# A graph mask turned by TensorE: four packed byte columns in place of sixteen bf16 blocks

## The chip, the cores and the metric

One core of a Trainium2 chip runs the whole program. The metric is the device time of one execution in microseconds, as the median of several runs.

## What is computed

Sixteen graphs of 512 nodes, with features `x` (16, 512, 256) in fp32 and adjacency `adj` (16, 512, 512) in int32 (mostly zero, the diagonal always one). Each graph goes through three attention layers, all with a mask from `adj`:

```
h = max(layernorm(x), 0)
mask = (adj > 0) | eye
h = elu(gat(h, mask, W1, 4 heads))        # softmax over the source nodes (axis 1)
h = gat(h, mask, W2, 1 head)
x = x + h
h = max(layernorm(x), 0);  Wh = h @ W
e = leaky(s_i[:, :, None] + s_j[:, None, :]);  e = where(adj > 0, e, -9e15)
attention = softmax(e, axis=1);  x = x + leaky(attention @ Wh)
```

The first two layers sum over the mask's rows, the third over its columns. So the third layer needs the mask turned (transposed), and the number of entries in each of its rows, to know the empty ones.

## The kernel before

**Stages.** `steps` runs one step per graph with four graphs in flight: `after` (t+1) is loaded and normalised, `front` (t) goes through layer 1, `back` (t-1) through layer 2 and the projection of layer 3, `tail` (t-2) through the weights of layer 3, and `late` (t-3) through its sums and the output. Each engine has its instructions written out by hand in one order (`step` in the blocks of sync, gpsimd, scalar, vector and tensor), and nothing reorders them: a waiting instruction holds up all that stands behind it on its engine. Engines meet at semaphores. All values are tiles of 128 partitions; 512 nodes are NC = 4 chunks of 128.

**PSUM.** The eight banks are four rings of two (`Ring`): TURN for transposes, PROJ for projections, SUMS for the weighted sums, ROWS for rows spread over the partitions. A ring numbers its uses in order; use n waits until use n-2 has been freed.

**The mask.** VectorE makes `mask` (two slots, bf16, 128 x 4 x 512) from `adj_in` at the end of the step before (L1117, `mask_made`). TensorE turns it in sixteen blocks of 128 x 128 bf16, eight to a bank (L1333 to L1342), between the last proj1 (L1332) and the `peaks` of layer 1 (L1344). ScalarE copies each turned chunk to `maskT` and counts its rows by `accum_out` (`mask_turned`, L551 to L560): in step 0 around the score exponentials (L625, L629), later behind the first output piece `leaky_out(s.late, 0)` (L668 to L673). VectorE's `own_edges` (L968 to L975) sets the diagonal in `mask`; it waits until the transposes have read it. In step 0 it stands ahead of `scores1` (L1016), later behind it (L1020).

**What stands around it.** TensorE's step begins with the projections of layer 1 (`proj1`, eight groups, L1324 to L1332). ScalarE copies each group out of its bank (L490). When the last has been copied, VectorE reduces four scores per node to `peak` (L855), TensorE turns them into rows in four fp32 transposes (`peaks`, L1228), VectorE takes the maxima and makes `reach` and `rel` (`scores1`, L869 to L883), and ScalarE takes the exponentials (`score_exps`, L521 to L524). TensorE meanwhile goes on with `spread_row` of layer 3 (L1236) and the four groups of `proj2` (L1219). In step 0 ScalarE has also the weights of layers 2 and 3 to prepare (`take_w2_w3`, L594 to L599), for whose first two pieces TensorE waits ahead of head 0 (`w23_turned_made`, L1391). The scaling of `xl2` by ScalarE (L679) stands behind `mask_turned` and `spread_exp(s, 1)`, and the sums of layer 2 (`sum2`, L1253) wait for it.

**The output tile.** `o` (128 x 4 x 256 fp32) takes layer 3's result: ScalarE writes it (`leaky_out`, L541 to L549), GpSimd adds the residue (L434), SP stores it (L376).

Of the kernel before, what the change touches and what calls it, by code (L numbers as in the profile page):

```python
# [6 lines left out]
P = 128  # L7
F32 = mybir.dt.float32
F32R = mybir.dt.float32r
BF16 = mybir.dt.bfloat16  # L10
I32 = mybir.dt.int32
ALU = mybir.AluOpType
ACT = mybir.ActivationFunctionType
AX = mybir.AxisListType
# [3 lines left out]
NODES = 512  # L18
# [5 lines left out]
NC = NODES // P  # L24
KC = DIM // P
EPS = 1e-5
SLOPE = 0.2
FALL = 1.0 - SLOPE


# [9 lines left out]
def graph(n):  # L40

    return Graph(n, n // 2, n % 2, n % 3) if 0 <= n < BATCHES else None
# [29 lines left out]
def uses(*names):  # L72

    def order(s):
        return [(name, i, of(s, name)) for name, count in names if of(s, name) for i in range(count)]

    return order
# [37 lines left out]
            + uses(("head1", 2), ("head2", 2), ("head3", 2))(s))  # L115


TURN = Ring(uses(("mask", 2), ("hn1", KC), ("elu0", 1), ("hn2", KC), ("elu1", 1), ("elu2", 1), ("elu3", 1)))
PROJ = Ring(lambda s: (uses(("proj1", 2 * NC))(s) if s.t != 1 else [])
            + ([("proj1", i, s.after) for i in range(2 * NC)] if s.t == 0 else [])  # L120
            + uses(("proj2", NC), ("proj3", NC))(s))
# [34 lines left out]
def gat_block(nc, x, adj, W1, src1, dst1, b1, W2, src2, dst2, b2, W3, a3, out):  # L156
    with ExitStack() as ctx:
        def sb(name, shape, dt=F32):
            return ctx.enter_context(nc.sbuf_tensor(name, shape, dt))
# [4 lines left out]
        def sem(name):  # L164
            return ctx.enter_context(nc.semaphore(name))


        ident = sb("ident", [P, P])
        ident_b = sb("ident_b", [P, P], BF16)
# [12 lines left out]
        x_in = [sb(f"x_in{s}", [P, NC, DIM]) for s in range(2)]  # L182
        adj_in = sb("adj_in", [P, NC, NODES], I32)
        xb = [sb(f"xb{s}", [P, NC, DIM]) for s in range(3)]
        mask = [sb(f"mask{s}", [P, NC, NODES], BF16) for s in range(2)]
        maskT = [sb(f"maskT{s}", [P, NC, NODES], BF16) for s in range(3)]
        count = [sb(f"count{s}", [P, NC]) for s in range(2)]
        keep = sb("keep", [P, NC])
        empty = sb("empty", [P, NC])
# [47 lines left out]
        rz3 = sb("rz3", [P, NC])  # L237
        o = sb("o", [P, NC, DIM])
        o_last = prob1[0][:, :, 0:DIM]

        w1_whole = prob2[:].rearrange("p c n -> p (c n)")[:, 0:KC * W1_WIDTH
                                                          ].rearrange("p (k f) -> p k f", k=KC)
# [8 lines left out]
        turn_b = [bank(f"turn{i}") for i in range(2)]  # L251
# [13 lines left out]
        out_stored = sem("out_stored")  # L265
# [15 lines left out]
        pool_settled = sem("pool_settled")  # L281
        eps_added = [sem(f"eps_added{i}") for i in range(2)]
        mask_made = sem("mask_made")
        xb_made = sem("xb_made")
        var_made = [sem(f"var_made{i}") for i in range(2)]
        rstd_made = [sem(f"rstd_made{i}") for i in range(2)]
# [3 lines left out]
        turn_full, turn_free = sem("turn_full"), sem("turn_free")  # L290
# [103 lines left out]
        def _(pool):  # L394
# [4 lines left out]
            pool.wait_ge(pool_settled, 1)  # L399
            nc.gpsimd.affine_select(out=ident[:], in_=ident[:], compare_op=ALU.not_equal, fill=1.0, base=0,  # L400
                                    pattern=[[-1, P]], channel_multiplier=1).then_inc(pool_consts, 1)
            def rstd(b, which, norm):

                pool.wait_ge(var_made[which], b.n + 1)
                nc.gpsimd.tensor_tensor(norm.var[:], norm.stats[:, :, 1], eps[:], ALU.add
                                        ).then_inc(eps_added[which], 1)
                pool.wait_ge(eps_added[which], b.n + 1)
                nc.gpsimd.tensor_tensor(norm.rstd[:], norm.var[:], half_power[:], ALU.pow
                                        ).then_inc(rstd_made[which], 1)
                pool.wait_ge(rstd_made[which], b.n + 1)  # L410
                nc.gpsimd.tensor_tensor(norm.scaled_mean[:], norm.stats[:, :, 0], norm.rstd[:], ALU.mult
                                        ).then_inc(mean_scaled[which], 1)
# [73 lines left out]
        def _(act):  # L486
# [32 lines left out]
            def score_exps(b, which, sc, low):  # L519

                act.wait_ge(reach_made[which], b.n + 1)  # L521
                nc.scalar.activation(sc.q[:], sc.reach, ACT.Exp, scale=-FALL).then_inc(q_made[which], 1)
                nc.scalar.activation(sc.r[:], sc.rel[:], ACT.Exp, scale=FALL)
                nc.scalar.activation(low, sc.rel[:], ACT.Exp, scale=SLOPE).then_inc(r_made[which], 1)  # L524

# [22 lines left out]
                nc.scalar.activation(out_of(b)[:, 2 * a:2 * a + 2, :], sums_b[k][:].rearrange("p (c f) -> p c f", c=2),  # L548
                                     ACT.Prelu, bias=0.0, alpha=SLOPE).then_inc(sums_free, 1)  # L549

            def mask_turned(s, j):  # L551

                use, b = TURN.use(s, "mask", j)
                act.wait_ge(turn_full, use + 1)
                for k in range(2):
                    c = 2 * j + k
                    last = nc.scalar.activation(maskT[s.front.third][:, c, :],
                                                turn_b[b][:].bitcast(BF16)[:, k * NODES:(k + 1) * NODES], ACT.Copy,
                                                accum_out=count[s.front.slot][:, c:c + 1])
                last.then_inc(turn_free, 1)  # L560

# [17 lines left out]
            def low_row(s):  # L579

                use, k = ROWS.use(s, "row3")
                act.wait_ge(rows_full, ROWS_PE.use(s, "row3")[0] + 1)
                nc.scalar.activation(row3[:], rows_b[k][:], ACT.Copy, scale=SLOPE).then_inc(low_row_made, 1)  # L583

# [21 lines left out]
            def step(s):  # L606
# [14 lines left out]
                    proj1(s, 3)  # L621
                if s.t == 0:
                    normalise(s.after, 0, norm1, x_in[s.after.slot], range(NC // 2, NC))
                if s.t == 0:
                    mask_turned(s, 0)  # L625
                if s.front:
                    score_exps(s.front, 0, sc1, y1[:, :, :, HEAD_DIM])
                if s.t == 0:
                    mask_turned(s, 1)  # L629
                if s.back:  # L630
                    from_proj(s, "proj2", 0, xl2[:, 0, :])
                if s.tail:
# [32 lines left out]
                    leaky_out(s.tail, 1)  # L665
                if s.back:
                    score_exps(s.back, 1, sc2, xl2[:, :, DIM:DIM + 1])
                if s.late:  # L668
                    leaky_out(s.late, 0)
                if s.front and s.back:  # L670
                    mask_turned(s, 0)
                    mask_turned(s, 1)
                    spread_exp(s, 1)  # L673
                if s.late and s.t != BATCHES:
                    leaky_out(s.late, 1)
                if s.back:
                    act.wait_ge(r_made[1], s.back.n + 1)
                    for c in range(NC):
                        nc.scalar.activation(xl2[:, c, 0:DIM], xl2[:, c, 0:DIM], ACT.Copy,  # L679
                                             scale=xl2[:, c, DIM:DIM + 1]).then_inc(y2_made, 1)  # L680
# [76 lines left out]
        def _(dve):  # L757
# [7 lines left out]


            nc.vector.memset(minus_one[:], -1.0)
            dve.wait_ge(pool_consts, 1)
            nc.vector.tensor_copy(ident_b[:], ident[:])
            prepared = [0]  # L770
# [196 lines left out]

            def own_edges(s):  # L968

                use, _ = TURN.use(s, "mask", 1)  # L970
                dve.wait_ge(turn_full, use + 1)
                for c in range(NC):
                    own = mask[s.front.slot][:, c, c * P:(c + 1) * P]
                    last = nc.vector.tensor_tensor(own, own, ident_b[:], ALU.max)
                settle(last)  # L975
# [158 lines left out]
        def _(pe):  # L1134
            def turn_bank(s, name, i=0):
                use, b = TURN.use(s, name, i)
                if older(use):
                    pe.wait_ge(turn_free, use - 1)
                return turn_b[b]
# [118 lines left out]
            def head(s, h, a):  # L1258
# [3 lines left out]
                for j in range(2):  # L1262
                    weigh(s, f"head{h}", a, j, 2, 0, prob1[h % 2], s.front.n * (HEADS * NC) + h * NC, HEAD_DIM + 1,
                          lambda c: y1[:, c, h, :], 2 * a + j)

            def turn_elu(s, b, h):
                pe.wait_ge(elu_made, b.n * HEADS + (h + 1))
                T = turn_bank(s, f"elu{h}")
                for c in range(NC):
                    last = nc.tensor.transpose(T[:, c * P:(c + 1) * P], elu[h % 2][:, c, :], ident[:])  # L1270
                last.then_inc(turn_full, 1)
# [5 lines left out]
            def proj2(s, c):  # L1277
                project(s, "proj2", c, h2T, c, [[w[:, k, :] for k in range(HEADS)] for w in w2])
# [39 lines left out]
            def step(s):  # L1318
# [11 lines left out]
                    proj1(s, 2)  # L1330
                if s.front:
                    proj1(s, 3)  # L1332
                    pe.wait_ge(mask_made, s.front.n + 1)  # L1333
                    for j in range(2):
                        T = turn_bank(s, "mask", j)[:].bitcast(BF16)
                        for k in range(2):
                            for c in range(NC):
                                at = k * NODES + c * P
                                last = nc.tensor.transpose(T[:, at:at + P],  # L1339
                                                           mask[s.front.slot][:, c, (2 * j + k) * P:(2 * j + k + 1) * P],  # L1340
                                                           ident_b[:])
                        last.then_inc(turn_full, 1)  # L1342
                if s.front:
                    peaks(s, s.front, "1", 0, sc1)  # L1344
                if s.tail and s.t != 2:
# [1 line left out]
                if s.back:  # L1347
                    if s.t == 1:
                        pe.wait_ge(w_ready, 1)
                        pe.wait_ge(features_split, 2)  # L1350
                    if s.t == BATCHES:
                        sum3(s.late, 0)
                    pe.wait_ge(lo_made, WHOLE.before(s))
                    proj2(s, 0)
                if s.back:
                    proj2(s, 1)
                    proj2(s, 2)
# [72 lines left out]
                if s.back:  # L1430
                    use, _ = WHOLE.use(s, "hn2", KC - 1)
# [38 lines left out]
```

## Time and profile before

| | us |
|---|---|
| median of 3 runs (lowest, highest) | 839.04 (836.92, 840.61) |
| the profiled execution | 837.82 |
| its span, first to last instruction | 835.7 |
| TensorE busy, matmul (share) | 812.9 (97%) |
| VectorE busy | 659.1 (79%) |
| ScalarE busy | 577.0 (69%) |
| GpSimd busy | 362.6 (43%) |
| mean granted TensorE clock | 0.993 of full |

A matmul's busy time in the profile is its own duration, while the next one starts before it has ended; what a group of matmuls costs TensorE is read from the distance of starts or from the chain of waits. A wait in square brackets behind a row is the engine's idle time just before it, and the instruction that ended it.

### The profile page before, as it was taken

How to read it: one execution, taken by the hardware profiler on the slowest of the kernel's cores; microseconds unless marked ns; L12 is line 12 of the kernel's file. 1: busy time of each engine (PE TensorE's matmuls, PEld its weight loads, DVE VectorE, ACT ScalarE, POOL GpSimd, SP SyncE). 2: the span in 40 equal slices, each digit the busy share in tenths (PEclk: the TensorE clock that was granted, in tenths of full speed). 3: DMA queues.
4: the chain of work that ended last, by engine and by line, in shares of the span. 5: the costliest groups of instructions: out<-in, count | busy, mean ns of one | idle time of the engine just before them, and what ended most of it. 6: DMA issues, size and time to landing. Idle time of an engine off the chain costs nothing.

```text
span 835.7 us, 16769 instructions
## 1 busy us (share of the span) xinstructions
PE 812.9 (97%) x6119; PEld 769.9 (92%) x6119; DVE 659.1 (79%) x1769; ACT 577.0 (69%) x1226; POOL 362.6 (43%) x373
## 2 busy tenths in 40 slices
PE   8898979999999999999999999999999999999997
PEld 8897969999999999999999999999999999999986
DVE  5857788796978879697887969788797978869664
ACT  3645758676877767677776778767677876765744
POOL 1642534436255443535444453544444454442420
PEclk9999999999999999999999999999999999999999
DMA  6221110311312031131213112111311312011001
GB/s 233 52 71 45 53 64 2 102 51 55 99 51 77 28 102 51 53 102 51 61 43 102 51 53 101 51 53 51 102 53 51 102 35 69 26 39 39 2 26 50
DMA packets 43920, 52.19 MB, mean 62 GB/s; under 512 B 10288, under 2 KB 27584, under 8 KB 43840
## 3 DMA queue, kind: packets, MB, share of 16 engines
q1 hardware_dynamic: 43840, 51.13, 18.8%
q8 instruction: 49, 0.80, 0.4%
q14 instruction: 31, 0.25, 0.1%
HBM read 42.61 MB, written 8.52 MB: 61 GB/s over the span
## 4 chain that ended last, share of the span: by engine, by line
PE 93%; DVE 4%; ACT 1%; issue 1%; DMA 0%; POOL 0%; DVEq 0%; ACTq 0%
PE sums L1253 41%; PE proj L1219 28%; PE sums L1292 12%; PE turn L1205 3%; PE turn L1270 3%; PE rows L1236 2%; PE turn L1339 2%; DVE prob L908 2%; PE rows L1228 1%; PE sums L1307 1%; DVE prob L952 0%; DMA x_in<-in_x 0%; DVE prob L962 0%; DVE elu L932 0%; DVE halves L836 0%
## 5 line engine op out<-in xcount | busy, mean ns | idle before, releaser
L1253 PE MATMUL sums<-y,prob 128*128 128x129 f32 x2048 | 243.3, 275 | 0.7 <-DVE prob L908 0.5
L1253 PEld LDWEIGHTS sums<-y,prob 128*128 128x128 f32 x2048 | 236.6, 192 | 2.6 <-DVE prob L908 1.1
L908 DVE SCALAR_TENSOR_TENSOR prob<-rows,r,mask 128x512 f32<-128x512 f32 x320 | 222.7, 744 | 8.7 <-PE rows L1236 8.7
L1219 PE MATMUL proj<-w,hT 128*128 128x264 f32 (+2 forms) x1152 | 153.8, 290 | 0.9 <-DVE w L780 0.6
L490 ACT COPY xl<-proj 128x258 f32<-128x258 f32 (+2 forms) x256 | 95.8, 375 | 77.6 <-PE proj L1219 75.8
L1219 PEld LDWEIGHTS proj<-w,hT 128*128 128x128 f32 x1152 | 144.6, 190 | 3.2 <-issue 1.2
L427 POOL TENSOR_TENSOR hT<-whole,hT 128x512 fp32r<-128x512 f32 x60 | 77.1, 1295 | 133.8 <-ACT hT L505 133.8
L427 POOL TENSOR_TENSOR h2T<-whole,h2T 128x512 fp32r<-128x512 f32 x64 | 89.6, 1400 | 98.0 <-ACT h2T L505 98.0
L1253 PE MATMUL sums<-xl,prob 128*128 128x257 f32 x512 | 119.1, 391 | 5.9 <-ACT xl L679 3.1
L1253 PEld LDWEIGHTS sums<-xl,prob 128*128 128x128 f32 x512 | 97.8, 194 | 23.8 <-issue 6.3
L1292 PE MATMUL sums<-xl,prob 128*128 128x256 f32 x480 | 110.5, 378 | 0.0
L1219 PE MATMUL proj<-w,h2T 128*128 128x258 f32 x768 | 97.4, 286 | 1.0 <-ACT xl L490 1.0
L1292 PEld LDWEIGHTS sums<-xl,prob 128*128 128x128 f32 x480 | 87.4, 189 | 11.6
L1219 PEld LDWEIGHTS proj<-w,h2T 128*128 128x128 f32 x768 | 93.8, 190 | 1.2 <-ACT xl L490 1.2
L434 POOL TENSOR_TENSOR o<-o,xb 128x512 f32<-128x512 f32 x30 | 38.7, 1289 | 124.9 <-ACT o L548 124.9
L924 DVE SCALAR_TENSOR_TENSOR z<-sums,rz,bias 128x128 f32<-128x128 f32 x256 | 78.1, 347 | 4.5
L499 ACT ACTIVATE whole<-turn,minus_one 128x512 f32<-128x512 f32 x64 | 43.9, 686 | 51.2 <-PE turn L1270 50.2
L443 POOL TENSOR_TENSOR y<-xl,y 128x512 f32<-128x512 f32 x64 | 65.2, 1051 | 31.7 <-ACT y L524 31.7
L576 ACT ACTIVATE rows<-reach_row 128x512 f32<-128x512 f32 x60 | 65.6, 1094 | 5.3 <-DVEq L912 5.3
L932 DVE SCALAR_TENSOR_TENSOR elu<-elu,z 128x512 f32<-128x512 f32 x64 | 55.7, 870 | 15.4 <-ACT elu L535 15.4
L499 ACT ACTIVATE whole<-turn 128x512 f32<-128x512 f32 x60 | 35.5, 591 | 35.7 <-PE turn L1205 35.7
L952 DVE SCALAR_TENSOR_TENSOR prob<-row,low_col,rows 128x512 f32<-128x512 f32 x64 | 43.7, 743 | 19.4 <-ACT row L583 19.4
(109 smaller groups left out, 1067.1 us busy)
## 6 DMA issues: line engine op xcount, KB each, us to landing
adj_in<-in_adj SPq DMA_DIRECT2D x16, 1024.0 KB, 5.0
reach_row<-reach_dram SPq DMA_DIRECT2D x60, 256.0 KB, 3.7
x_in<-in_x SPq DMA_DIRECT2D x16, 512.0 KB, 3.7
out_x<-o SPq DMA_DIRECT2D x15, 512.0 KB, 3.0
prob<-in_L_gnn_W SPq DMA_DIRECT2D x1, 512.0 KB, 4.4
xl<-in_L_gnn_W SPq DMA_DIRECT2D x1, 512.0 KB, 7.5
out_x<-prob SPq DMA_DIRECT2D x2, 256.0 KB, 2.1
xl<-in_L_gnn_W SPq DMA_DIRECT2D x1, 256.0 KB, 7.6
```

Source lines behind the costliest of these rows:

```text
L427: nc.gpsimd.tensor_tensor(parts[1][:, at, :], whole[b][:], parts[0][:, at, :].bitcast(F32), ALU.subtract).then_inc(lo_made, 1)
L443: nc.gpsimd.tensor_tensor(y1[:, :, h, 0:HEAD_DIM], xl1[:, :, h * HEAD_DIM:(h + 1) * HEAD_DIM], y1[:, :, h, HEAD_DIM:HEAD_DIM + 1].to_broad ...
L490: nc.scalar.copy(dst, proj_b[b][:, 0:dst.shape[-1]]).then_inc(proj_free, 1)
L499: nc.scalar.activation(whole[k][:], turn_b[b][:], function, bias=bias).then_inc(turn_free, 1)
L576: nc.scalar.activation(by_chunk(rows_b[k][:]), by_node(reach_row[:, h, :]), ACT.Exp, scale=-FALL).then_inc(rows_written, 1)
L908: nc.vector.scalar_tensor_tensor(out=into[:, c, :], in0=rows_b[k][:], scalar=sc.r[:, c, i:i + 1], in1=mask[b.slot][:, c, :], op0=ALU.max, ...
L924: last = nc.vector.scalar_tensor_tensor(out=z1[h % 2][:, 2 * a + c, :], in0=S[:, c, 0:HEAD_DIM], scalar=rz1[:, 2 * h + a, c:c + 1], in1=bi ...
L932: nc.vector.scalar_tensor_tensor(out=elu[h % 2][:], in0=elu[h % 2][:], scalar=1.0, in1=z1[h % 2][:], op0=ALU.min, op1=ALU.max).then_inc(el ...
L952: nc.vector.scalar_tensor_tensor(out=into, in0=row3[:], scalar=low_col[:, c:c + 1], in1=rows_b[k][:], op0=ALU.add, op1=ALU.max).then_inc(e ...
L1219: last = nc.tensor.matmul(proj_b[b][:, 0:n], parts[a][:, k, c * P:(c + 1) * P], w[v][k], start=(k == 0 and a == 0 and v == 0), stop=(k == ...
L1253: last = nc.tensor.matmul(sums_b[k][:, j * n:(j + 1) * n], weight[:, c, d * P:(d + 1) * P], y(c), start=(c == 0), stop=(c == NC - 1))
L1292: last = nc.tensor.matmul(sums_b[k][:, (d % 2) * DIM:(d % 2 + 1) * DIM], prob3[b.slot][:, c, d * P:(d + 1) * P], xl3[b.slot][:, c, 0:DIM], ...
```

## The change

Before the mask is turned, ScalarE packs its four column chunks into one tile of 4-byte words (the first 2 KB per partition of `o`, which is idle then): byte u of word n is 64 - mask[n + 128 u]. Four fp32 transposes turn the words and with them all four chunks. ScalarE reads byte c of each turned word and makes 64 - byte, the mask again, as it goes to `maskT`. The mask takes one use of TURN in place of two. On TensorE the transposes stand behind the first group of `proj2`, no longer ahead of `peaks`. On ScalarE the pack stands ahead of the score exponentials, and waits for the mask, for the turning of the one before, and for the store that last read `o`; in step 0 all four chunks are turned behind the exponentials. `own_edges` waits for the pack. `leaky_out` of the late graph, which overwrites the packed words, waits until they are turned.

```diff
-TURN = Ring(uses(("mask", 2), ("hn1", KC), ("elu0", 1), ...
+TURN = Ring(uses(("mask", 1), ("hn1", KC), ("elu0", 1), ...
...
+        byte = sb("byte", [P, 1])
+        packed = o[:].rearrange("p c d -> p (c d)")[:, 0:NC * P].rearrange("p (c n) -> p c n", c=NC)
+        packed_bytes = o[:].rearrange("p c d -> p (c d)")[:, 0:NC * P].bitcast(U8).rearrange("p (c n u) -> p c u n", c=NC, u=NC)
...
-            def mask_turned(s, j):
-
-                use, b = TURN.use(s, "mask", j)
+            def pack_mask(s):
+
+                if s.front.n:
+                    act.wait_ge(turn_full, TURN.use(None, "mask", 0, graph(s.front.n - 1))[0] + 1)
+                act.wait_ge(mask_made, s.front.n + 1)
+                if s.front.n > 3:
+                    act.wait_ge(out_stored, (s.front.n - 3) * 16)
+                nc.scalar.activation(packed_bytes, mask[s.front.slot][:].rearrange("p c (u n) -> p c u n", u=NC),
+                                     ACT.Identity, bias=byte[:], scale=-1.0).then_inc(mask_packed, 1)
+
+            def mask_turned(s):
+
+                use, b = TURN.use(s, "mask")
                 act.wait_ge(turn_full, use + 1)
-                for k in range(2):
-                    c = 2 * j + k
-                    last = nc.scalar.activation(maskT[s.front.third][:, c, :],
-                                                turn_b[b][:].bitcast(BF16)[:, k * NODES:(k + 1) * NODES], ACT.Copy,
+                T = turn_b[b][:].bitcast(U8).rearrange("p (n u) -> p u n", u=NC)
+                for c in range(NC):
+                    last = nc.scalar.activation(maskT[s.front.third][:, c, :], T[:, c, :], ACT.Identity, bias=byte[:], scale=-1.0,
                                                 accum_out=count[s.front.slot][:, c:c + 1])
                 last.then_inc(turn_free, 1)
...
-                if s.t == 0:
-                    mask_turned(s, 0)
                 if s.front:
+                    pack_mask(s)
                     score_exps(s.front, 0, sc1, y1[:, :, :, HEAD_DIM])
                 if s.t == 0:
-                    mask_turned(s, 1)
+                    mask_turned(s)
...
+                if s.late and s.front:
+                    act.wait_ge(turn_full, TURN.use(s, "mask")[0] + 1)
                 if s.late:
                     leaky_out(s.late, 0)
                 if s.front and s.back:
-                    mask_turned(s, 0)
-                    mask_turned(s, 1)
+                    mask_turned(s)
                     spread_exp(s, 1)
...
             def own_edges(s):
 
-                use, _ = TURN.use(s, "mask", 1)
-                dve.wait_ge(turn_full, use + 1)
+                dve.wait_ge(mask_packed, s.front.n + 1)
...
+            def turn_mask(s):
+
+                pe.wait_ge(mask_packed, s.front.n + 1)
+                T = turn_bank(s, "mask")
+                for c in range(NC):
+                    last = nc.tensor.transpose(T[:, c * P:(c + 1) * P], packed[:, c, :], ident[:])
+                last.then_inc(turn_full, 1)
...
                     proj1(s, 3)
-                    pe.wait_ge(mask_made, s.front.n + 1)
-                    for j in range(2):
-                        T = turn_bank(s, "mask", j)[:].bitcast(BF16)
-                        for k in range(2):
-                            for c in range(NC):
-                                at = k * NODES + c * P
-                                last = nc.tensor.transpose(T[:, at:at + P],
-                                                           mask[s.front.slot][:, c, (2 * j + k) * P:(2 * j + k + 1) * P],
-                                                           ident_b[:])
-                        last.then_inc(turn_full, 1)
                 if s.front:
                     peaks(s, s.front, "1", 0, sc1)
...
                     proj2(s, 0)
+                if s.front:
+                    turn_mask(s)
                 if s.back:
                     proj2(s, 1)
```

## Rows read from the trace of the kernel before

**Rows 1.** The page's chain that ended last: its shares by engine
```profile
PE 93%; DVE 4%; ACT 1%; issue 1%; DMA 0%; POOL 0%; DVEq 0%; ACTq 0%
```

**Rows 2.** Table of windows, one steady step: busy us (instructions) by engine, clock, DMA
```profile
core 0: us, PE busy (x) PEld busy (x) DVE busy (x) ACT busy (x) POOL busy (x), PEclk, DMA share, GB/s
...
448.00:497.00 49.00, 49.00 (x376) 46.73 (x374) 40.59 (x109) 36.25 (x77) 22.80 (x23) 1.00 0.20 66
```

**Rows 3.** Chain of waits in order of time, steady steps 8 and 9: start, us, what
```profile
447.95 0.91 PE turn L1339 x16
...
448.86 0.44 PE rows L1228 x4
...
449.73 5.80 PE proj L1219 x48
...
497.05 0.91 PE turn L1339 x16
```

**Rows 4.** Order of time at the changed place of one steady step: start, us, engine
```profile
447.99 0.38 ACT L490 COPY xl<-proj 128x264 f32<-128x264 f32 x1 [0.36 <-PE proj L1219]
...
448.39 0.18 DVE L855 TENSOR_REDUCE peak<-xl 128x4 f32<-128x16 f32 x1 [0.70 <-ACT xl L490]
...
448.64 0.41 PEld L1228 LDWEIGHTS rows<-ident,peak 128*128 128x128 f32 x4
...
450.37 0.63 DVE L974 TENSOR_TENSOR mask<-mask,ident_b 128x128 bf16<-128x128 bf16 x4
...
450.50 0.23 ACT L522 ACTIVATE q<-reach 128x16 f32<-128x16 f32 x1 [2.13 <-DVE reach L883]
...
451.22 0.38 ACT L490 COPY xl<-proj 128x258 f32<-128x258 f32 x1 [0.26 <-PE proj L1219]
```

**Rows 5.** Order of time at the end of the program
```profile
818.31 0.16 DVE L855 TENSOR_REDUCE peak<-xl 128x1 f32<-128x4 f32 x1 [3.65 <-ACT xl L490]
...
818.53 0.13 PEld L1228 LDWEIGHTS rows<-ident,peak 128*128 128x128 f32 x1 [0.86 <-DVE peak L855]
```

**Rows 6.** ScalarE's groups by line and form: busy us, mean ns of one
```profile
L576 ACT ACTIVATE rows<-reach_row 128x512 f32<-128x512 f32 x60 | 65.6, 1094 | 5.3 <-DVEq L912 5.3
...
L499 ACT ACTIVATE whole<-turn,minus_one 128x512 f32<-128x512 f32 x64 | 43.9, 686 | 51.2 <-PE turn L1270 50.2
...
L557 ACT ACTIVATE maskT<-turn 128x512 bf16<-128x512 bf16 x64 | 37.1, 600 | 0.0
...
L499 ACT ACTIVATE whole<-turn 128x512 f32<-128x512 f32 x60 | 35.5, 591 | 35.7 <-PE turn L1205 35.7
...
L603 ACT CAST w<-xl 128x1024 fp32r<-128x1024 f32 x1 | 1.1, 1080 | 0.0
```

**Rows 7.** Step 0: order of time, and three pieces of the chain of waits
```profile
20.50 1.09 ACT L529 ACTIVATE hn<-x_in,shift,rstd 128x256 f32<-128x256 f32 x2
...
21.14 0.63 DVE L974 TENSOR_TENSOR mask<-mask,ident_b 128x128 bf16<-128x128 bf16 x4 [0.32 <-PE turn L1339]
...
22.96 0.23 ACT L522 ACTIVATE q<-reach 128x16 f32<-128x16 f32 x1 [0.22 <-DVE reach L883]
...
24.45 1.07 ACT L599 COPY prob<-sums 128x512 f32<-128x512 f32 x2
...
28.10 1.68 PE proj L1187 x16
...
30.68 1.91 PE sums L1253 x16
...
32.60 0.18 DVE rz L922
```

**Rows 8.** TensorE's waits in steps 1 and 2, and windows behind one and in steady state
```profile
70.23 0.98 PE L1253 MATMUL sums<-xl,prob 128*128 128x257 f32 x2 [2.78 <-DVE prob L908]
...
120.63 1.92 PE L1253 MATMUL sums<-xl,prob 128*128 128x257 f32 x6 [3.12 <-ACT xl L679]
...
120.60:129.70 9.10, 9.06 (x33) 7.26 (x34) 7.64 (x19) 7.47 (x14) 0.00 (x0) 0.81 0.01 3
...
417.40:424.60 7.20, 7.20 (x34) 6.22 (x34) 6.93 (x16) 5.42 (x11) 1.44 (x1) 1.00 0.46 144
```

More of the change, by code:

```diff
@@ L11 @@
 I32 = mybir.dt.int32
+U8 = mybir.dt.uint8
 ALU = mybir.AluOpType
@@ L27 @@
 SLOPE = 0.2
+BYTE = 64.0
 FALL = 1.0 - SLOPE
@@ L115, in sums_order @@
             + uses(("head1", 2), ("head2", 2), ("head3", 2))(s))
-TURN = Ring(uses(("mask", 2), ("hn1", KC), ("elu0", 1), ("hn2", KC), ("elu1", 1), ("elu2", 1), ("elu3", 1)))
+TURN = Ring(uses(("mask", 1), ("hn1", KC), ("elu0", 1), ("hn2", KC), ("elu1", 1), ("elu2", 1), ("elu3", 1)))
 PROJ = Ring(lambda s: (uses(("proj1", 2 * NC))(s) if s.t != 1 else [])
@@ L283, in gat_block @@
         mask_made = sem("mask_made")
+        mask_packed = sem("mask_packed")
         xb_made = sem("xb_made")
@@ L767, in _ @@
             nc.vector.memset(minus_one[:], -1.0)
+            nc.vector.memset(byte[:], BYTE)
             dve.wait_ge(pool_consts, 1)
```

## The prediction

> **What bounds the kernel now.** I read the shares of the chain of waits first [rows 1]: 93% of it runs through TensorE. The table of windows says how tight that is [rows 2]: in a steady step (49.10 us from 447.95 to 497.05 in rows 3; steps 3 to 15, 13 of them) TensorE's busy time is the whole window, 49.00 of 49.00 us, while VectorE and ScalarE have 8 and 13 us to spare. So in a steady step a saving or an addition on TensorE counts in full, unless a wait moves into its place, and work on the other engines counts only if it makes TensorE wait.
>
> Next the chain around the changed place [rows 3], then the order of time there [rows 4]. The reader is to see that the sixteen mask transposes are not merely work: they stand between the last proj1 matmul (the chain passes from the one to the other at 447.95) and the peaks transposes, which need a result that comes out of that same proj1 matmul, by way of ScalarE's copy (447.99 to 448.37) and VectorE's peak reduction (448.39 to 448.57). The first peaks weight load starts at 448.64, 0.07 us after the reduction's end. Some 0.06 us is what a wait on this reduction costs when TensorE has nothing to do: at the end of the program the reduction runs 818.31 to 818.47 and the load starts at 818.53, 0.06 us later [rows 5]. TensorE gets to peaks at just the moment when peaks could start anyway.
>
> **The change, part by part.**
> *Sixteen bf16 transposes removed from before peaks.* They take 0.91 us of TensorE per graph, 57 ns each [rows 3]. Without them TensorE runs dry after proj1 and waits for the reduction; peaks can start at 448.57 + 0.06 = 448.63 instead of 448.64. The gain is 0.01 us, so zero: the 0.91 us turns into a wait of 0.9 us. Nothing of that chain (matmul, copy, reduction) becomes faster. Bounds: 0 and 0.91 us; I take 0.
>
> *Four fp32 transposes added after proj2(0).* Four fp32 transposes of peaks take 0.44 us, 110 ns each [rows 3]. They stand between two matmul groups that run without a gap, so all of it counts: +0.44 us a step, 5.7 us in 13 steady steps. A count of instructions alone would suggest a quarter of 0.91, 0.23 us, and then 3.0 us instead of 5.7. The Trainium skill (TensorE: Matmul & The Clock Gate, section Weight-path perf modes) speaks against that shorter price: it grants the fast weight load only to operands that are not fp32. The trace agrees so far as fp32 has twice the spacing.
>
> *The pack on ScalarE, 128 x 2048, one byte written in every four.* No such write is in the trace. From below: a ScalarE instruction with a pointer bias costs 686 ns for 512 elements, and the step from 512 to more elements is about 0.84 ns each (CAST of 1024 elements 1080 ns; without pointer, 512 elements take 591 to 650), so 0.69 + 1536 x 0.00084 = 2.0 us [rows 6]. From above: the one strided ScalarE instruction, L576, which reads every fourth fp32 word, takes 1.09 us for 512 elements, so 4 x 1.09 = 4.4 us [rows 6]. I take 2.0, as the pack steps 4 bytes from element to element, which is the step of the contiguous fp32 rows, and not the 16 of L576. The Trainium skill (SBUF — State Buffer, the note on cachelines) has 16-byte lines, with a penalty for each access that goes to a new line; by that rule the pack stays at full rate and L576 pays on every element. L576's row agrees; that it holds for byte writes no row shows. By the rule the total is the 10.6 us below, by the upper row some 39 us.
> Where it lies: ScalarE is idle for 2.13 us after the last proj1 copy, waiting for the reach scores, until 450.50 [rows 4]. It starts when that copy ends, 448.37, at the latest, and so ends by 450.4, covered. Its result is wanted by TensorE after proj2(0), a quarter of 48 matmuls in 5.80 us [rows 3]: 449.5 + 1.45 = 450.95 (the chain's times stand 0.2 us behind the starts in rows 4: 448.86 against 448.64, hence 449.5 for 449.73). VectorE's own_edges want it at 450.37, and are followed there by work that waits for ScalarE anyway. Queued behind it on ScalarE are the score exponentials, then the copy of proj2(0). The copy has the bank back at 451.60; TensorE needs it before proj2(2), at about 452.8, so even a pack of 2.6 us would cost TensorE nothing. Its other waits are old: the store of `o` was issued a step earlier, behind the out addition.
>
> *The turned mask read back.* Identity with a pointer bias in place of Copy adds 95 ns each (686 against 591 [rows 6]), 0.38 us for four. In a steady step ScalarE has 13 us to spare and TensorE waits for none of its instructions [rows 2]: zero. In steps 1 and 2 the rows of head 1 and the scaling of xl2 (L679) wait behind it; TensorE waits 3.12 us for that scaling in step 2, and in step 1 2.78 us at the same place, there for VectorE's weights [rows 8]. I count 0.4 us in step 2 and half of it in step 1, where the two come close together, besides 0.44 for the four transposes in each: 1.5 us together.
>
> *Step 0*, where nothing covers [rows 7]. ScalarE's normalisation ends at 21.59, and the pack at about 23.5. VectorE's own_edges stand ahead of scores1 here and started at 21.14; now they start at 23.55, so +2.4 us for the scores, for ScalarE's exponentials (22.96 becomes 25.4) and for TensorE's q1 rows. Then ScalarE turns all four mask chunks at once, 4 x 0.69 us (L557's 600 ns and the 95 for the pointer), from 25.8 to 28.5, before take_w2_w3, which started at 24.45. TensorE's first head waits for the first two copies of that, 1.07 us: 29.6 in place of 25.5. A half-head is 16 matmuls, 1.9 us, and from the end of the first half to the reading of the sums 4.5 us pass (28.10 to 32.60): they are read at 36.0 instead of 32.60. Step 0 costs 3.4 us, all of it on the chain. SP's reach store and loads move with the scores, and land before ScalarE, itself 4 us later, asks for them; POOL too waits for what comes later.
>
> **Sum.** 3.4 + 1.5 + 5.7 = +10.6 us on the profiled execution's 837.82 us: 848.4. The median of the runs shown is 1.2 us above that execution, so 849.6; I give 849.5. A difference of 0.5%, 4.2 us, is about what a measurement of this kernel can tell from none.
>
> **Rivals.**
> *A, the pack is slow.* Byte writes behave as L576 does: 4.4 us. From 2.6 us on the pack decides, as TensorE then stands at the mask transposes until it ends: 448.3 + 4.4 = 452.7 instead of 450.95, 1.7 us in each of 15 steps, 26 us, and 2.4 more in step 0. Total 878. For it: the only strided row is at half rate. Against it: its step is four times as wide. 0.12.
> *B, the additions are hidden.* The transposes fall into a wait that opens elsewhere, or step 0 is caught up by the waits of 2.8 and 3.1 us in steps 1 and 2. If step 0 costs nothing and steps 1 and 2 nothing, 5.7 us stay (844.7); with half of the transposes hidden too, 842. Against it: TensorE busy for 49.00 of 49.00 us [rows 2], and in step 0 each link waits for the one before. 0.08 for a result within 0.5%.
> *C, faster.* The place is the wait before peaks. If peaks could start as soon as proj1 ends, each of 15 steps would win 0.91 - 0.44 = 0.47 us, 7.0 us, and with steps 0 to 2 free of loss it would be 832. It decides from the point where that wait is under 0.44 us. Rows 4 speak against it: copy and reduction alone end 0.62 us after the chain has left proj1 (447.95 to 448.57). 0.03.
> *D, the clock.* Where TensorE had stood idle for 3.12 us, the granted clock was 0.81 over the next 9.1 us, so part of it at 1.2 GHz, and the 32 matmuls that take 7.2 us at 1.00 took 9.1 [rows 8]. The new waits are 0.9 us in a steady step and up to 2.2 us in step 0, shorter than that. One more such stretch in steps 0 to 2 costs 1.9 us: a widening of the range.
>
> **How the numbers follow.** The forecast, slower by 5 to 20 us, has 0.77; A has 0.12; B 0.08; C 0.03. Slower by over 0.5%: 0.77 + 0.12 = 0.89, less 0.01 for the forecast's lower edge, 0.88. Within 0.5% 0.09, faster 0.03. The range starts at 844 (step 0 absorbed) and ends at 860 (a pack of 3.2 us, which adds 0.6 us in 15 steps, 9 us, or one or two slow-clock stretches with a lesser excess); a full A stays outside.
>
> **What would show it.** In the changed profile, a wait of TensorE before L1228's transposes on VectorE's peak, some 0.9 us in each of 13 steady steps, with the distance from proj1's last copy to peaks unchanged; four turn transposes in 0.44 us between proj2(0) and proj2(1), with no wait ahead of them; a pack of about 2.0 us with ScalarE's idle time before the exponentials down from 2.13 to 0.2 us; a steady step of 49.54 us instead of 49.10; the first rz at 36.0. A step that stays at 49.1 or falls, a wait of TensorE for mask_packed, or a pack above 2.6 us would make the prediction wrong.

## The result: slower by 1.4%

The changed kernel takes 851.5 us (848.36 to 852.47, 4 runs) against 839.11 us for the kernel before: 1.0144 times as long, with a 95% interval of 1.0126 to 1.0161. The profiled execution took 848.36 us with a span of 846.6 us, which is 10.9 us more than the span before.

### The profile after

The chain of waits, two steady steps (start, us, what; the lines answer to rows 3):

```profile
455.94 0.39 ACT xl L496
...
456.35 0.19 DVE peak L871
...
456.59 0.65 PE rows L1243 x4
457.24 0.44 PE rows L1251 x4
457.67 1.46 PE proj L1234 x12
459.13 0.44 PE turn L1286 x4
459.57 4.33 PE proj L1234 x36
...
506.08 0.65 PE rows L1243 x4
```

Before, the chain ran through TensorE alone here, and the mask transposes stood where now ScalarE's copy and VectorE's peak reduction stand. The wait that the transposes had filled is on the chain itself, and the four new transposes follow as 0.44 us of their own. From peaks to peaks it is 49.49 us, and 49.51 us on average from step 3 to step 15, against 49.10.

The order of time at the same place (answers to rows 4; a wait stands in brackets):

```profile
455.94 0.38 ACT L496 COPY xl<-proj 128x264 f32<-128x264 f32 x1 [0.38 <-PE proj L1234]
...
456.21 2.61 ACT L564 ACTIVATE o<-mask,byte 128x2048 uint8<-128x2048 bf16 x1
456.35 0.18 DVE L871 TENSOR_REDUCE peak<-xl 128x4 f32<-128x16 f32 x1 [0.73 <-ACT xl L496]
456.58 0.41 PEld L1243 LDWEIGHTS rows<-ident,peak 128*128 128x128 f32 x4 [0.89 <-DVE peak L871]
...
458.70 0.20 ACT L528 ACTIVATE q<-reach 128x16 f32<-128x16 f32 x1
...
458.86 1.49 DVE L989 TENSOR_TENSOR mask<-mask,ident_b 128x128 bf16<-128x128 bf16 x4 [0.46 <-ACT o L564]
458.88 0.45 PEld L1286 LDWEIGHTS turn<-ident,o 128*128 128x128 f32 x4
...
459.20 2.08 POOL L449 TENSOR_TENSOR y<-xl,y 128x512 f32<-128x512 f32 x2 [1.66 <-ACT y L530]
```

The first peaks weight load starts 0.64 us after ScalarE's copy has started; before it was 0.65 us [rows 4]. TensorE has waited 0.89 us for it. The pack lasts 2.61 us and ends at 458.82, and TensorE loads its first packed block at 458.88, with no wait: it is covered, but with nothing to spare. In steps 1 and 2 the four matmuls of row3 (0.44 us) do not stand ahead of this place, and there TensorE's load waits 0.41 us for the pack and also starts 0.06 us behind its end (62.58 and 62.64 in step 1).

Step 0, in order of time (answers to the first rows of rows 7; the last line is the chain's):

```profile
21.97 2.56 ACT L564 ACTIVATE o<-mask,byte 128x2048 uint8<-128x2048 bf16 x1
24.56 0.63 DVE L989 TENSOR_TENSOR mask<-mask,ident_b 128x128 bf16<-128x128 bf16 x4 [3.27 <-ACT o L564]
...
24.58 1.11 PE L1286 MATMUL turn<-ident,o 128*128 128x128 f32 x4 [2.58 <-ACT o L564]
...
26.39 0.23 ACT L528 ACTIVATE q<-reach 128x16 f32<-128x16 f32 x1 [1.86 <-DVE reach L899]
...
29.38 1.08 ACT L614 COPY prob<-sums 128x512 f32<-128x512 f32 x2
```
```profile
37.07 0.18 DVE rz L938
```

Where the 10.9 us of span come from, by marks that both chains have: up to the first rz +4.5 us (32.60 to 37.07), of which 0.5 us was there before the change has its first part (ScalarE's last proj1 copy of step 0 starts at 20.70 instead of 20.23; in the other profiles, with the same instructions up to there, anywhere from 19.25 to 21.88); from there to the peaks of step 3 +0.8; the twelve distances between the peaks of steps 3 and 15 +5.0; the rest, with one more set of four transposes, +0.7.

### The profile page after: what moved, and what is told of

It reads as the page before. It is cut to its first block, busy times and chain, and to the rows that moved or that the text cites. A ratio compares the mean times of both kernels' runs of the same rounds, so it can differ in the third digit from the quotient of the medians.

```text
span 846.6 us, 16429 instructions
## 1 busy us (share of the span) xinstructions
PE 808.8 (96%) x5927; PEld 763.4 (90%) x5927; DVE 673.8 (80%) x1770; ACT 620.0 (73%) x1242; POOL 362.9 (43%) x373
## 4 chain that ended last, share of the span: by engine, by line
PE 90%; DVE 4%; ACT 3%; issue 1%; DMA 0%; POOL 0%; DVEq 0%; ACTq 0%
PE sums L1268 40%; PE proj L1234 27%; PE sums L1315 12%; PE turn L1220 3%; PE turn L1293 3%; PE rows L1251 2%; PE rows L1243 1%; DVE prob L924 1%; ACT o L564 1%; PE turn L1286 1%; ACT xl L496 1%; PE sums L1330 1%; ACT maskT L573 1%; DVE prob L968 0%; DMA x_in<-in_x 0%
## 5 line engine op out<-in xcount | busy, mean ns | idle before, releaser
L1268 PE MATMUL sums<-xl,prob 128*128 128x257 f32 x512 | 117.3, 386 | 6.6 <-DVE z L940 3.5
L1234 PE MATMUL proj<-w,h2T 128*128 128x258 f32 x768 | 100.6, 286 | 1.0 <-ACT xl L496 1.0
L1315 PEld LDWEIGHTS sums<-xl,prob 128*128 128x128 f32 x480 | 87.3, 189 | 11.6
L885 DVE TENSOR_REDUCE top<-rows 128x1 f32<-128x128 f32 (+1 forms) x48 | 20.4, 425 | 39.1 <-PE rows L1243 39.0
```

What stands on the lines that cost most here:

```text
L1234: last = nc.tensor.matmul(proj_b[b][:, 0:n], parts[a][:, k, c * P:(c + 1) * P], w[v][k], start=(k == 0 and a == 0 and v == 0), stop=(k == ...
L1268: last = nc.tensor.matmul(sums_b[k][:, j * n:(j + 1) * n], weight[:, c, d * P:(d + 1) * P], y(c), start=(c == 0), stop=(c == NC - 1))
L1315: last = nc.tensor.matmul(sums_b[k][:, (d % 2) * DIM:(d % 2 + 1) * DIM], prob3[b.slot][:, c, d * P:(d + 1) * P], xl3[b.slot][:, c, 0:DIM], ...
```

## The experiments

Each run's own comparison is with the kernel before on the same chip (838.0 to 838.4 us).

### Sixteen transposes behind proj2(0)

```diff
-                    (sixteen mask transposes)
                 if s.front:
                     peaks(s, s.front, "1", 0, sc1)
...
                     proj2(s, 0)
+                if s.front and s.t != 0:
+                    turn_mask16(s)
```

> The kernel before with its sixteen bf16 mask transposes moved behind proj2(0), as the change places its four (step 0 left as it was); nothing is packed. Theory (cover): the 0.9 us between proj1 and peaks is the latency of copy and reduction, which the transposes only filled. So a wait of 0.9 us opens before peaks, the transposes cost their 0.91 us in the open, and the steady step is 50.0 us (49.10 before), in all about 850 to 851. Rival (the pack): the changed kernel's extra time comes from the pack and from what it delays on ScalarE and VectorE. Then this kernel, without a pack, stays at 839.

Measured: 871.85 us, 1.0396 (1.0381 to 1.0412). Neither number. The wait before peaks is there, and the transposes cost 0.88 us in the open; but the step is 51.45 us. In order of time:

```profile
465.60 0.65 PE L1228 MATMUL rows<-ident,peak 128*128 128x128 f32 x4 [0.68 <-DVE peak L855]
...
467.98 1.07 PE L1274 MATMUL turn<-ident_b,mask 128*128 128x128 bf16 x16
467.99 4.07 POOL L443 TENSOR_TENSOR y<-xl,y 128x512 f32<-128x512 f32 x4 [1.42 <-ACT y L524]
...
469.08 3.19 DVE L974 TENSOR_TENSOR mask<-mask,ident_b 128x128 bf16<-128x128 bf16 x4 [1.66 <-PE turn L1274]
...
472.31 2.72 DVE L952 SCALAR_TENSOR_TENSOR prob<-row,low_col,rows 128x512 f32<-128x512 f32 x4
```

own_edges waits until the mask is read, 1.66 us, and its four instructions, 0.63 us before [rows 4], then take 3.19 us, all but the last 0.2 us of it beside GpSimd's four `y` instructions. VectorE's long stretch from L952 on starts late, and TensorE waits for VectorE further down: 0.86 us for the next `peak` (at 476.02) and 0.3 us for `z`. So this run had two causes in one; the next one takes the second away.

### Sixteen transposes behind row3

```diff
                     spread_row(s, "row3", sc3.rel, reach_made[2], s.tail.n + 1)
+                if s.front and s.t != 0:
+                    turn_mask16(s)
                 if s.back:
```

> The kernel before with its sixteen bf16 transposes behind peaks and row3, ahead of proj2(0), so that they are read before VectorE gets to own_edges and own_edges is not pushed under GpSimd's y instructions, as it was in the run with them behind proj2(0). Cover theory: a wait of 0.9 us opens before peaks and the transposes cost 0.9 us in the open: steady step 49.98 us, in all about 850. Rival (the place before peaks costs nothing; the whole loss of the other run was own_edges under GpSimd): 49.1 us and 839.

Measured: 853.2 us, 1.0176 (1.0162 to 1.0190).

```profile
408.27 0.65 PE L1228 MATMUL rows<-ident,peak 128*128 128x128 f32 x4 [0.69 <-DVE peak L855]
409.20 1.06 PE L1274 MATMUL turn<-ident_b,mask 128*128 128x128 bf16 x16
...
458.28 0.65 PE L1228 MATMUL rows<-ident,peak 128*128 128x128 f32 x4 [0.69 <-DVE peak L855]
```

The step is 50.01 us, 0.91 more than before, in a kernel that packs nothing and turns the same sixteen blocks. In the steady step the cover theory holds to the hundredth: moved out of the latency between proj1 and peaks, the transposes cost what they had hidden. The whole time is 3 us above the 850 expected: steps 1 and 2 lose their cover too, which that sum had left out, and from the peaks of step 0 to those of step 3 it takes 2.5 us more than before.

### proj2(0) ahead of peaks, packed and not packed

```diff
+                if s.back and s.t > 2 and s.t != BATCHES:
+                    pe.wait_ge(lo_made, WHOLE.before(s))
+                    proj2(s, 0)
                 if s.front:
                     peaks(s, s.front, "1", 0, sc1)
...
                     proj2(s, 1)
+                if s.front and s.t > 2:
+                    turn_mask(s)
```

> The changed kernel with proj2(0) ahead of peaks in steps 3 to 15, and the four mask transposes behind proj2(1). Cover theory: proj2(0) (1.45 us) fills the wait, so the step falls from 49.51 to about 48.65 us, 11 us in 13 steps, to about 840, although peaks themselves come 0.5 us later; what is left over the kernel before is step 0's 4 us, less the 0.47 us a step that packing saves. Rival (the pack): the order of TensorE matters little, and it stays at 850, or is slower as the scores come later.

> The kernel before with proj2(0) ahead of peaks in steps 3 to 15 and its sixteen bf16 transposes behind it and row3. Cover theory: the filling work is swapped (proj2(0) instead of the transposes), so the steady step stays at 49.10 us and the time at 839 (steps 1 and 2, where the transposes stay uncovered, may add 1 us or 2). If the order with proj2(0) first were better in itself, this would gain as well.

Measured: packed 844.4 us, 1.0070 (1.0055 to 1.0085); not packed (the sixteen transposes behind row3) 841.6 us, 1.0037 (1.0024 to 1.0050). The packed one, order of time:

```profile
407.47 0.60 PE L1243 MATMUL rows<-ident,peak 128*128 128x128 f32 x4
...
424.60 7.21 PE L1268 MATMUL sums<-xl,prob 128*128 128x257 f32 x32 [0.29 <-DVE z L940]
...
456.45 0.60 PE L1243 MATMUL rows<-ident,peak 128*128 128x128 f32 x4
```

No wait before peaks, and a step of 48.98 us instead of 49.50: the wait was real time that other work can fill. But only 0.52 of the 0.9 us came back, and the time is 844.4 us where 840 were expected. 0.29 us stand as a new wait of TensorE for VectorE's `z`, ahead of the sums of layer 2. The one that is not packed has 49.21 us a step (403.27 to 452.48 on its chain), 0.1 more than expected, for which its steady steps show no new wait of TensorE, and 841.6 us is 0.4% above the kernel before, where 839 and 1 or 2 us for steps 1 and 2 were expected. So with the wait filled in both, packing is 0.23 us a step shorter, where 0.45 were expected.

### ScalarE's order

```diff
                     pack_mask(s)
+                if 2 < s.t < BATCHES:
+                    from_proj(s, "proj2", 0, xl2[:, 0, :])
+                    low_row(s)
                 if s.front:
                     score_exps(s.front, 0, sc1, y1[:, :, :, HEAD_DIM])
```

> The changed kernel with proj2(0) ahead of peaks in steps 3 to 15, and on ScalarE the copy of proj2(0) and low_row ahead of the score exponentials. With proj2(0) first alone the step was 48.98 us and not the 48.65 expected, and TensorE waited 0.29 us for VectorE's z ahead of the sums of layer 2. Theory: VectorE's unbroken stretch from exponents3 to z began late because ScalarE's low_row came late; ahead of the exponentials it starts some 0.7 us earlier, the wait goes and the step is 48.7 us, 3.5 us less in 13 steps: about 841. Rival: z waits for something else, and the step stays at 48.98.

Measured: 842.94 us, 1.0053 (1.0040 to 1.0067). The step went from 48.98 to 48.90 us, not to 48.7, and the wait for `z` from 0.29 to 0.20. Missed, and VectorE's lines show where the time went (order of time):

```profile
458.66 2.72 DVE L973 SCALAR_TENSOR_TENSOR prob<-row,low_col,rows 128x512 f32<-128x512 f32 x4
461.31 1.29 DVE L983 SCALAR_TENSOR_TENSOR prob<-maskT,empty,prob 128x512 f32<-128x512 bf16 x1
...
462.77 1.27 DVE L983 SCALAR_TENSOR_TENSOR prob<-maskT,empty,prob 128x512 f32<-128x512 bf16 x1
...
464.75 0.74 DVE L983 SCALAR_TENSOR_TENSOR prob<-maskT,empty,prob 128x512 f32<-128x512 bf16 x1
```

The stretch does start 0.70 us earlier after peaks (2.41 us instead of 3.11). Two of the weights3 instructions then take 1.3 us each instead of 0.74, in the time of GpSimd's `y`, and the earlier start is spent. In the run before this one a single one was stretched, to 1.21 us.

### The start

> As the changed kernel with proj2(0) first, and in step 0 own_edges behind scores1, as in all other steps. Theory: in step 0 the scores no longer wait for the pack; ScalarE's exponentials still stand behind it, and start at about 24.6 us instead of 26.4. So 1.8 us less than with proj2(0) first alone: about 838 to 839, the step at 48.65. Rival: step 0's loss is ScalarE's four mask copies ahead of take_w2_w3, and moving own_edges gives nothing.

With own_edges behind scores1 in step 0 (an exchange of two calls): 843.33 us, 1.0050 (1.0031 to 1.0068), beside 844.4 (1.0055 to 1.0085) without it. The intervals overlap, so nothing is shown by the time. In its profile the exponentials do come as soon as the pack ends (3.7 us after ScalarE's last proj1 copy has started, 5.7 in the run without the exchange), but TensorE's q1 rows stand behind the mask transposes and the turning of w2 in its queue. At the sixteen matmuls that follow head 0's first half (33.43, L1200) only 0.4 us of the 2.0 are left: they start 11.6 us after that copy, against 12.0, and the other run had the lower clock on the way there (0.67 from 20 to 30 us, 0.83 here). The sums themselves are read 17.9 us after it (21.87 to 39.73), against 16.7 without the exchange (20.62 to 37.27), because here the granted clock was 0.50 from 36.0 to 39.3 us, that is 1.2 GHz, when the last of them ran. So own_edges alone did not set the start.

> The changed kernel with steps 0 to 2 as before (sixteen transposes ahead of peaks, no pack) and the packing from step 3 on. Theory: the first steps' loss goes, the steady step stays at 49.51 us: steps 3 to 15 cost 0.41 us each, 5.3 us in 13, so about 844 to 845. Rival (the starting steps' loss is spread over later waits): no better than the changed kernel.

The edit: `TURN` takes two uses of the mask up to step 2, and those steps take the old path. Measured: 843.78 us, 1.0063 (1.0048 to 1.0078), that is 5.35 us over before, as 13 x 0.41 = 5.3 says. The changed kernel is 12.4 us over its own kernel before, so the old path in steps 0 to 2 gives back 7.0 us. The changed profile shows 4.8 us in the steps up to the peaks of step 3 (4.0 and 0.8). The other 2 us it can't show, since the profiled execution was the changed kernel's shortest: 848.36 us at a mean granted clock of 0.994, while the other three took 851.0 to 852.5 us at 0.985 to 0.988. With the old path in steps 0 to 2, four executions lay within 843.4 to 844.1, at 0.992 to 0.994. But the packed run with proj2(0) first has the changed kernel's instructions in steps 0 to 2, and its profile caught such an execution (0.988). Two windows of the changed kernel's profile, then the same two of that run's (granted clock third from the end):

```profile
20.00:40.00 20.00, 16.07 (x127) 15.14 (x126) 10.87 (x27) 15.12 (x28) 10.43 (x9) 0.91 0.11 28
40.00:60.00 20.00, 16.31 (x134) 15.23 (x132) 14.70 (x40) 9.41 (x20) 8.11 (x7) 1.00 0.25 80
```
```profile
20.00:40.00 20.00, 16.73 (x124) 16.28 (x124) 10.67 (x27) 15.06 (x28) 10.51 (x9) 0.83 0.10 28
40.00:60.00 20.00, 17.09 (x131) 16.38 (x130) 14.77 (x41) 8.83 (x17) 7.01 (x5) 0.91 0.23 71
```

From the peaks of step 0 to those of step 3 it takes 141.4 us (21.26 to 162.64), and the changed kernel's profile 138.2 (21.34 to 159.53). 0.6 of the difference is proj2(0), which stands ahead of the later peaks there (1.45 us in place of the wait of 0.89); the other 2.6 us go with the lower clock. From 20 to 104 us the mean granted clock is 0.90 to 0.92 in five of the six profiles of kernels that pack from step 0 on, 0.98 in the sixth, the changed kernel's, and 0.96 to 0.98 in the six that do not pack there. So in most executions the packed start costs clock as well. Which of its waits does it, no run tried by itself.

### The pack itself

> The changed kernel with one more ScalarE instruction ahead of the pack, into the second 2 KB of o, in four forms by the graph's number: 2048 bytes written side by side; 2048 bytes at every fourth place, in 4 rows of 512 instead of 16 rows of 128; 1024 bf16 side by side; 512 fp32 side by side. All read the mask and have the pointer bias. It tells where the pack's 2.61 us come from, against my 2.0. If the byte step of four is the cost: 2.0 us side by side and 2.6 in 4 rows. If the short rows cost: 2.0 in 4 rows too. If 1-byte output is slow as such: 2.6 in both, and 1024 bf16 at 1.1. If bf16 input from this tile is slow: all above 0.69 + 0.84 ns an element.

This kernel writes values that nothing reads (one execution, 876.4 us). ScalarE's groups by line and form (the last number ahead of the second bar is the mean ns of one):

```profile
L576 ACT ACTIVATE o<-mask,byte 128x2048 uint8<-128x2048 bf16 x16 | 41.2, 2576 | 0.0
...
L570 ACT ACTIVATE o<-mask,byte 128x2048 uint8<-128x2048 bf16 x4 | 10.4, 2609 | 0.0
L568 ACT ACTIVATE o<-mask,byte 128x2048 uint8<-128x2048 bf16 x4 | 8.0, 2001 | 0.0
L573 ACT ACTIVATE o<-mask,byte 128x1024 bf16<-128x1024 bf16 x4 | 4.6, 1152 | 0.0
L575 ACT ACTIVATE o<-mask,byte 128x512 f32<-128x512 bf16 x4 | 2.9, 725 | 0.0
```

L568 writes its bytes side by side: 2.00 us, my figure. L570 puts them at every fourth place in long rows: 2.61 us, like the pack itself (L576). So neither the 1-byte output nor the short rows cost; the step of four bytes costs 0.30 ns an element, 0.61 us in all.

> The changed kernel with the pack issued twice in steps 3 to 15 (the first into the second 2 KB of o, where nobody reads it), 5.2 us of ScalarE instead of 2.6. This prices the rival that a slow pack decides. TensorE wants the packed words 2.3 us after the peaks transposes begin; now they come 2.6 us later than before, with a margin of 0.15 us: a wait of about 2.5 us at the mask transposes, at least 32 us in 13 steps, 883 or more. If ScalarE's time there were covered, it would stay at 851.

Measured: 890.6 us, 1.0629 (1.0609 to 1.0648), 39 us more than the changed kernel. Order of time, the mask transposes of three steps with the second pack ahead of one, and two windows (busy us by engine, then the granted clock, third number from the end):

```profile
430.70 0.66 PE L1291 MATMUL turn<-ident,o 128*128 128x128 f32 x4 [2.18 <-ACT o L569]
...
481.49 2.54 ACT L569 ACTIVATE o<-mask,byte 128x2048 uint8<-128x2048 bf16 x1
...
484.08 0.66 PE L1291 MATMUL turn<-ident,o 128*128 128x128 f32 x4 [2.18 <-ACT o L569]
...
535.96 0.66 PE L1291 MATMUL turn<-ident,o 128*128 128x128 f32 x4 [2.18 <-ACT o L569]
```
```profile
426.00:430.60 4.60, 2.52 (x20) 2.31 (x20) 1.10 (x4) 4.60 (x3) 0.78 (x3) 1.00 0.06 2
430.60:440.00 9.40, 9.30 (x55) 8.91 (x56) 7.01 (x19) 5.85 (x17) 4.08 (x4) 0.82 0.30 112
```

The second pack opened a wait of 2.2 us at the mask transposes in every step (2.5 expected), and made the step 51.9 us (484.08 to 535.96), 2.4 us more: 31 us in 13 steps. Five of the twelve distances are 53.4 us (430.70 to 484.08 is one), 1.5 us longer again, and in the one shown the granted clock was 0.82 over the 9.4 us behind the wait. By step, the mean granted clock is 0.97 in each of the five, and 1.00 in each of the other seven. Those five make 7.5 us, and 31 + 7.5 is nearly all of the 39 us. It also shows how near the pack in the changed kernel is to deciding. Here the load that waits for the pack starts 0.05 us behind the pack's end (481.49 + 2.54 = 484.03, and 484.08); in the changed kernel 0.06 us lie between the two, so 0.01 us is left.

### What the two give together

> The kernel of the ScalarE-order run with steps 0 to 2 as in the kernel before. If both theories hold, the 13 steady steps are 0.4 us shorter than before (48.7 against 49.10), and the start costs nothing: 833 to 834, faster than the kernel before by 0.6%. If packing has another cost, it stays at 839 or above.

Measured: 836.16 us (835.35 to 836.44, 7 runs), 0.9971 (0.9960 to 0.9981): the packed mask with the wait filled, and the old path in steps 0 to 2, is 2.3 us faster than the kernel before, and so better than both kernels. How much of it ScalarE's new order would give with the sixteen transposes was not run. I had expected 833 to 834; its step is 48.90 us instead of 48.7, for the same reason as in the run of ScalarE's order.

## Why the prediction was right, and where it was not

**The gain of the sixteen transposes, taken as zero: right.** The wait of 0.89 us stands in their place, and peaks come 0.64 instead of 0.65 us after the copy's start. Sixteen transposes merely moved (behind row3) gave the same 0.9 us again from the other side. The step grew by 0.41, where the four new transposes take 0.44 on the chain; earlier peaks are 0.01 of the 0.03 between them, and the rest the profiles do not place.

**The four fp32 transposes, 0.44 us: right**, and 5.3 us in 13 steps against the 5.7 of the sum.

**The pack, 2.0 us: wrong size.** It takes 2.61 us; the byte step costs 0.3 ns an element, for which I had taken nothing. I had chosen the lower bound because the step of 4 bytes is that of contiguous fp32, and supported it by the note on cachelines of the Trainium skill (SBUF — State Buffer). By that rule four such bytes in a 16-byte line go at full rate; the runs with bytes side by side and four apart (2.00 and 2.61 us) show that on a ScalarE write they do not. Rival A was nearly there: 2.6 us was my own threshold, and 0.01 us of margin was left where I had seen 0.5 (450.4 to 450.95). A pack above 2.6 us and a wait of TensorE for `mask_packed` were also two of my signs that the prediction is wrong. The first came by a hundredth and cost the steady step nothing; the second came in steps 0 to 2.

**Steps 1 and 2, 1.5 us: 0.8 in the profile.** TensorE did wait for the pack there, 0.41 us in each, which I had left out. Against that, behind one of the two old waits the clock did not fall: the 32 matmuls of layer 2's sums took 7.40 us in step 1, and 8.9 before.

**Step 0, 3.4 us: right in mechanism, 4.0 us in size.** The difference is the pack's 0.6 us, as the links behind it came as worked out.

**Rival D, the clock, was priced for one stretch of 1.9 us, and dismissed for step 0** because a wait of 2.2 us was shorter than the 3.12 us behind which it had been seen to fall. The wait was 2.58 us, and the four transposes behind it took 1.11 us, nearly twice their 0.60, with a granted clock of 0.91 from 20 to 40 us against 1.00 before. In the usual execution there is more of it: 2.6 us by the profile with proj2(0) first, about 2 by the run with the old start. The sum of 10.6 us met the profiled execution's +10.5 us because errors cancel: step 0 came out larger, steps 1 and 2 and the steady step smaller, and 0.5 us at the start is from elsewhere. That it met so closely is luck. The other 2 us of the median's +12.4 are this clock. Rivals A, B and C are out: the pack was covered in every steady step, nothing was hidden, nothing came back.

## What to carry to other kernels

Work on the bounding engine that stands between a result and the return of something made from it is often free; before counting its removal as a gain, ask what the next instruction on that engine waits for, and how long that takes alone. Here the removal became one only with another piece of the same engine's work put in its place, and the old start kept. An engine's covered instruction has a margin, and it is worth reading to the hundredth: doubled, the pack of 2.6 us cost 2.4 us a step, and 3.9 where the clock fell behind the wait.

## What was not expected of the hardware

- ScalarE writing bytes four apart: 1.27 ns an element (2609 ns for 2048) against 0.98 side by side (2001 ns), the fixed part included.
- VectorE's instructions on bf16 masks are slower beside GpSimd. own_edges took 0.63 us in four and 1.49 us when it met the start of `y`, 3.19 us when it lay almost wholly under it; in the changed kernel its longest single instruction took 1.08 us, the shortest 0.22, and one of GpSimd's takes 1.05. weights3 went from 0.74 to 1.29 us. The fp32 instructions of exponents3 (four in 2.72 us) did not change. The slowed ones take both of their tiles from SBUF, and exponents3 takes one of its own from PSUM (`rows`), so no run tells the type from the place. The Trainium skill (SBUF — State Buffer, Terms) has a port pair that VectorE and GpSimd lock for a full instruction, during which the other is fully blocked. The 1.08 us against GpSimd's 1.05 agree with it; no run tried it by itself.
- A wait of TensorE of 2.2 us in every step went with a lower granted clock in five of twelve steps (0.82 over 9.4 us behind the wait in the one shown, 0.97 over each of the five steps), where the changed kernel, with a wait of 0.9 us in every step, shows 1.00 in a steady step.
